# Flow convolution as three fp32r products, and a new order in ScalarE's slot

## The chip, the cores and the metric

One core of a Trainium2 chip runs the whole kernel. The metric is the device time of one execution in microseconds; an execution of the kernel before was also taken with the hardware profiler.

## The reference

Input x is (4, 64, 256, 256) in float32. The reference computes, per image:

```
xg = mean of x over channels; gx, gy = Sobel of xg
slope = sqrt(gx^2 + gy^2 + 1e-6); terrain = [xg, slope, gx/slope, gy/slope] tiled 64 times
h = lrelu(bn(conv1x1(terrain, tfp_w1)));  logits = conv1x1(h, tfp_w2)          # 8 directions
cur = logits
3 times:
    w = softmax(cur)
    d = lrelu(bn(conv3x3([w, logits], fuc_w1)))                                # 16 -> 32, the flow convolution
    cur = cur + conv1x1(d, fuc_w2)
final = softmax(cur); convergence = sigmoid(inflow(final)); entropy = -sum(final log final) / log 8
gully, ridge = halves of conv3x3(x, carver_w)                                  # 64 -> 128
out = x + conv1x1([x, convergence * gully, entropy * ridge], fusion_w)
```

All of it is float32. The kernel folds the fusion weights into the carver's, so that the main work is one 3x3 convolution of x with 128 outputs, scaled by the two maps.

## The kernel before, in words

The image is cut into 64 blocks of 16 rows (four images, `BPI` = 16 blocks each). Work is laid out by hand on a time line of slots (`class Schedule`): slot number s, and every stage of block b stands at a fixed offset plus 8b, so each residue of s modulo 8 always holds the same work (a few steps of a half image come once in 64 slots). Every engine runs `for s in S.slots()` through its own program with its steps in one fixed order, and semaphores tie the engines together. An engine executes in that order: a step that waits holds everything behind it.

**TensorE** in slot s (the loop at the end of `program`): `conv(s)` (line 1046), `turn(s + 1)` (1087), `turn_back(s - 1)` (1072), `hp(...)` (1010), then `main(s)` (1103) or, before slot 69, two products that keep it warm (1128); last `second_layers(s)` (1057). `main` is one product into PX (L1112), nine taps (L1118), three and two more (L1120 to L1122), all fp32r with 512 columns. `turn` transposes eight pixel rows of the softmax (WW) or of the logits (LW) into the bank TP (L1100). `conv` is the flow convolution: one f32 product of K1 with WT into the only bank CP (L1054), which the trace shows as two products. It waits for `wt_made` (WT is copied) and for `cp_read` (CP's former content is read).

**ScalarE** in slot s: the read of the second layers' bank into KT if there was a group in slot s - 1 (L739), then the three fp32r copies of a piece of x (XL L763, XH L764, XS L767), the upper half of the tile of the slot before into SZ (L774, named SU there), the copy of TP into WT for the next slot's convolution (L780), the read of HP (`read_hp`: FT L701, HD L708 and others), the exponential for the maps (IN, L786), then either the LC copy of CP (L796, for the convolution of the logits' half) or the Prelu of D (L801), and the exponential of the softmax (L805). LC copies come in slots 0 and 3 modulo 8, second-layer groups in slots 2, 5 and 7, pieces of x in slots 0, 1, 3, 4, 6 and 7.

**VectorE** in slot s: T (L896) and the sum in PX (L899) for the tile of the slot before, the end of a softmax (L908, L909), D from CP (L918), the logits' copy LE (L929) or the update of CUR (L945), the output half XO (L955), the start of a softmax (L969, L971), and in slots 7 and 0 the maps (L979 to L993). **GpSimd** adds chunks of x for the mean, normalises the softmax, makes its own three copies of each piece of x and lays out the rows WW and LW. **SyncE** issues the loop's transfers in one order (x, halos, maps, stores), each behind its waits; ScalarE's queue loads the weights at the start.

The offsets that matter here:

```
CONV_AT = {("lc", 0): 16, ("lc", 1): 19, (0, 0): 20, (0, 1): 21, (1, 0): 33, (1, 1): 34, (2, 0): 46, (2, 1): 47}
MAIN_AT = 69
GROUP_AT = {7: "logits", 2: (1, 2), 5: (0,)}
PIECE_AT = (-5, -4, -2, -1, 1, 2)
PIECE_NEED = (1, 2, 2, 3, 4, 4, 5, 5)
```

PIECE_AT counts from MAIN_AT; PIECE_NEED says which piece each of a block's eight tiles needs first.

Of the kernel before, what the change touches and what calls it, by code (L numbers as in the profile page):

```python
# [7 lines left out]
f32 = mybir.dt.float32  # L8
f32r = mybir.dt.float32r
ACT = mybir.ActivationFunctionType  # L10
ALU = mybir.AluOpType
AXX = mybir.AxisListType.X

P = 128
C = 64
# [4 lines left out]
BANK = 512  # L20
# [166 lines left out]
def program(nc, B, x, vec, tfp1, w2p, mask, fuc1, fuc2, carver, wfgr, wfx, ident, ce, out):  # L187
# [3 lines left out]
    with ctx:  # L191
        def sb(name, shape, dt=f32):
            return ctx.enter_context(nc.sbuf_tensor(name, shape, dt))
# [4 lines left out]
        def sem(name):  # L198
            return ctx.enter_context(nc.semaphore(name))
# [7 lines left out]
        ID = sb("ID", [P, P])  # L207
        T1 = sb("T1", [QPX * PARTS, 4, P], f32r)
        W2P = sb("W2P", [P, 4 * FL])
        K1 = sb("K1", [P, 2, P])  # L210
        K2 = sb("K2", [P, 4 * FL])
        GB = sb("GB", [P, 4])
        EPS = sb("EPS", [P, 1])
# [25 lines left out]
        HW = sb("HW", [P, 2, 2, CR * FL])  # L239
        CUR = sb("CUR", [P, 4, 2, CR * FL])  # L240
        LC = sb("LC", [P, 8, BANK])
        WT = sb("WT", [P, 2, BANK])
        D = sb("D", [P, 4, BANK])
        E = sb("E", [P, 2, 2, CR * FL])
        MX = sb("MX", [P, 2, 2 * CR])
# [21 lines left out]
        W1 = CBf[0:QPX * PARTS, 768:768 + 3 * C]  # L267
        MK = CBf[0:QPX * PARTS, 1024:1024 + 2 * 4 * P].rearrange("p (h k m) -> p h k m", h=2, k=4)
        MT = CBf[0:QPX * PARTS, 2048:2048 + 4 * P].rearrange("p (k m) -> p k m", k=4)
        LCf = LC[:].rearrange("p g n -> p (g n)")  # L270
        XCS = [XC[:]] + [LCf[:, k * CCH * W:(k + 1) * CCH * W].rearrange("p (c w) -> p c w", w=W) for k in range(2)]

# [24 lines left out]
        rows_done = {x: sem(f"rows{x}") for x in ("lw", 0, 1, 2, 3)}  # L297
        turned = sem("turned")
        wt_made = sem("wt_made")
        conv_made = sem("conv_made")  # L300
        cp_read = sem("cp_read")
        d_made = sem("d_made")
# [228 lines left out]
        def _(pool):  # L531
# [7 lines left out]
            for k in range(2):  # L539
# [2 lines left out]
                c.step(nc.gpsimd.tensor_tensor(GB[:, 2 * k + 1:2 * k + 2], b, GB[:, 2 * k:2 * k + 1], ALU.mult))  # L542
                c.step(nc.gpsimd.tensor_tensor(GB[:, 2 * k + 1:2 * k + 2], GB[:, 2 * k + 1:2 * k + 2], beta, ALU.add))

            w1, w1h, w1l = (W1[:, n * C:n * C + C] for n in range(3))
            for n in (32, 16, 8, 4, 2):
                c.step(nc.gpsimd.tensor_tensor(W1R[:, :, 0:n], W1R[:, :, 0:n], W1R[:, :, n:2 * n], ALU.add))
# [128 lines left out]
        @block.scalar  # L676
        def _(act):
            for dst, src in [(VEC[:], vec), (ID[:], ident), (MK, mask), (CW, carver), (WF, wfgr), (WFX, wfx),
                             (W2P[:], w2p), (K1[:], fuc1), (K2[:], fuc2)]:
                act.dma_start(dst, src).then_inc(weights_loaded, 16)  # L680
            for q in range(QPX * PARTS // 4):
                act.dma_start(W1R[4 * q:4 * q + 4].rearrange("p o r -> p (o r)"), tfp1).then_inc(weights_loaded, 16)
# [68 lines left out]
            for s in S.slots():  # L751
                if s - 1 in S.group:
                    read_group(s - 1)
                piece = S.piece_at(s)
                if piece is not None:
                    b, q = piece
                    if q % 3 == 0:
                        act.wait_ge(x_loaded[q // 3], x_count[b, q // 3])
                    if b > 0:
                        act.wait_ge(sums_made, (b - 1) * TPB + PIECE_FREE[q] + 1)  # L760
                    lines = slice(q * PSL, q * PSL + PSL)
                    above = max(1, q * PSL)
                    nc.scalar.activation(XL[C:P, lines], XF[:, lines], ACT.Copy).then_inc(hi_made, 1)  # L763
                    nc.scalar.activation(XH[C:P, above - 1:q * PSL + PSL - 1], XF[:, above:q * PSL + PSL],  # L764
                                         ACT.Copy).then_inc(hi_made, 1)
                    low = slice(max(2, q * PSL), q * PSL + PSL)
                    nc.scalar.activation(XS[C:P, low.start - 2:low.stop - 2], XF[:, low, 1:1 + W],  # L767
                                         ACT.Copy).then_inc(hi_made, 1)
                m = S.tile_at(s - 1)
                if m is not None:  # L770
                    act.wait_ge(summed, m + 1)
                    if m >= 2:
                        act.wait_ge(done, m - 1)
                    nc.scalar.activation(SU[:, m % 2], PX[m % 2][C:P, :], ACT.Copy).then_inc(upper_read, 1)  # L774
                if s + 1 in S.conv:
                    n = S.conv_no[S.conv[s + 1]]
                    act.wait_ge(turned, n)
                    if n > 2:
                        act.wait_ge(conv_made, n - 2)
                    nc.scalar.activation(WT[:, n % 2], TP[:], ACT.Copy).then_inc(wt_made, 1)  # L780
                if s in S.hp:
                    read_hp(s)
                b = S.block_at(s, MAPS_AT + 1)
                if b is not None:
                    act.wait_ge(inflow_made, b + 1)
                    nc.scalar.activation(IN[:, 3], IN[:, 0], ACT.Exp, scale=-1.0).then_inc(decay_made, 1)  # L786
                if s in S.conv:
                    kind, b, g = S.conv[s]
                    n = S.conv_no[kind, b, g]
                    if kind == "lc":  # L790
                        act.wait_ge(conv_made, n)
                        if b >= 4:
                            act.wait_ge(cp_read, S.conv_no[2, b - 4, g])
                        else:
                            act.wait_ge(mean_made, 1)
                        nc.scalar.activation(LC[:, (2 * b + g) % 8], CP[:], ACT.Identity, bias=GB[:, 3:4],  # L796
                                             scale=GB[:, 2:3]).then_inc(cp_read, 1)
                    else:
                        rn = S.round_no[kind, b, g]
                        act.wait_ge(cp_read, n)  # L800
                        nc.scalar.activation(D[:, rn % 4], D[:, rn % 4], ACT.Prelu, alpha=0.2).then_inc(d_made, 1)  # L801
                if s in S.soft:
                    n = S.soft_no[S.soft[s]]
                    act.wait_ge(exp_in, n)
                    nc.scalar.activation(E[:, n % 2], E[:, n % 2], ACT.Exp).then_inc(exp_out, 1)  # L805
                b = S.block_at(s, MAPS_AT)
                if b is not None:
                    act.wait_ge(rows_done[3], b + 2)
                    if b > 0:
                        act.wait_ge(mp_made, b)  # L810
                    nc.scalar.activation(by_pixel(LN[:]), own(3, b), ACT.Ln, bias=EPS[:]).then_inc(ln_done, 1)
                b = S.block_at(s, TERRAIN_AT)
                if b is not None:
                    j = b % BPI
                    act.wait_ge(feats_done, 2 * (b // BPI) + (1 if j < UNIT_ROWS[0][1] // CR else 2))
                    if b >= 2:
                        act.wait_ge(hp_made, S.hp_no["features", b - 2])
                    for col in range(2):
                        f = FEAT[:, :, col, j * CR:(j + 1) * CR]
                        dst = FP[:, b % 2].rearrange("p (h c) s -> p h c s", c=2)[:, :, col]  # L820
                        src = shifted(f, [[1, CR], [2 * H, 4]])
                        for dup in range(2):
                            got = nc.scalar.activation(dst[:, :, 8 * dup:8 * dup + 4].bitcast(f32r), src, ACT.Copy)
                        got.then_inc(feat_hi, 1)
                k = S.band_at(s, 9)
                if k is not None:
                    slope(k)

        @block.vector
        def _(dve):  # L830
# [54 lines left out]
            for s in S.slots():  # L885
# [25 lines left out]
                if s in S.conv and S.conv[s][0] != "lc":  # L911
# [4 lines left out]
                    if rn > 4:  # L916
                        dve.wait_ge(hp_made, taken_by[rn - 4])
                    nc.vector.scalar_tensor_tensor(D[:, rn % 4], CP[:], GB[:, 2:3], LC[:, (2 * b + g) % 8], ALU.mult,  # L918
                                                   ALU.add).then_inc(cp_read, 1)

                b = S.block_at(s, LOGITS_AT)
                if b is not None:
                    op_written(s)
# [76 lines left out]
        def _(pe):  # L1000
# [45 lines left out]
            def conv(s):  # L1046
                tile = S.conv.get(s)
                if tile is None:
                    return
                n = S.conv_no[tile]  # L1050
                pe.wait_ge(wt_made, n)
                if n > 1:
                    pe.wait_ge(cp_read, n - 1)
                nc.tensor.matmul(CP[:], K1[:, 1 if tile[0] == "lc" else 0, :], WT[:, n % 2], start=True,  # L1054
                                 stop=True).then_inc(conv_made, 1)

            def second_layers(s):

# [28 lines left out]
            def turn(s):  # L1087
                tile = S.conv.get(s)
                if tile is None:
                    return  # L1090
                kind, b, g = tile
                n = S.conv_no[tile]
                if n > 1:
                    pe.wait_ge(wt_made, n - 1)
                x_ = "lw" if kind == "lc" else kind
                pe.wait_ge(rows_done[x_], b + 1 + g)
                for w in range(4):
                    row = g * (CR // 2) + 2 * w
                    src = tile_of(x_)[:, b % 2, row:row + 4].rearrange("p h c k -> p (h c k)")
                    last = nc.tensor.transpose(TP[:, w * P:w * P + P], src, ID[:])  # L1100
                last.then_inc(turned, 1)
# [106 lines left out]
```

## Time and profile before

| | us |
|---|---|
| median of 3 runs | 3202.48 (3200.68 to 3206.90) |
| the profiled execution | 3195.51 |
| its span, first to last instruction | 3193.7 |
| busy: TensorE, VectorE, ScalarE, GpSimd | 2992.8 (94%), 2266.4 (71%), 2327.0 (73%), 2217.4 (69%) |
| granted TensorE clock, mean | 0.988 |

The profiled execution lies 7 below the median. A row of the trace has the start, the duration, the engine (PE is TensorE, DVE VectorE, ACT ScalarE), the line of the kernel, the operation and the tiles as output<-inputs. "[idle before <-releaser]" tells how long the engine stood idle and what ended that. Durations of instructions that follow each other can overlap, so starts are the safer thing to subtract.

### The profile page before, as it was taken

Reading aid. Unit: us, or ns where it says so; the run is one execution under the profiler, and the core shown is the slowest. Engines: PE = TensorE matmul, PEld = TensorE weight load, DVE = VectorE, ACT = ScalarE, POOL = GpSimd, SP = SyncE. Lnnn points to the kernel's source line nnn. Section 1 sums busy time; section 2 is a strip of 40 time slices with the busy share of each in tenths; the row PEclk is TensorE's granted clock in tenths of the full one; section 3 lists DMA queues with packets and bytes.
Section 4 is the critical chain, followed back from the end, with each engine's and each line's share of the span. In section 5 each row is a group of like instructions: output and inputs, shape, how many; then the busy total and the mean of one; then the engine's idle time right before and its main releaser. Section 6 shows DMA issues by size and latency. Waiting matters only on the chain.

```text
span 3193.7 us, 46844 instructions
## 1 busy us (share of the span) xinstructions
PE 2992.8 (94%) x13658; PEld 2061.4 (65%) x13658; DVE 2266.4 (71%) x3933; ACT 2327.0 (73%) x3951; POOL 2217.4 (69%) x3264
## 2 busy tenths in 40 slices
PE   1677999999999999999999999999999999999998
PEld 1334666666666666666666666666666666666676
DVE  5134777777777777777777777777777777777776
ACT  1356777778778777777777787777778777877664
POOL 3646777777777778677777777777776566656664
PEclk9799999999999999999999999999999999999999
DMA  5313555555555555555555555555554544554565
GB/s 152 104 52 90 132 135 131 124 131 137 136 120 135 137 130 127 134 131 137 132 130 124 132 137 140 123 133 131 131 116 101 121 102 110 116 117 106 115 140 108
DMA packets 282444, 394.35 MB, mean 123 GB/s; under 512 B 32416, under 2 KB 257296, under 8 KB 257520
## 3 DMA queue, kind: packets, MB, share of 16 engines
q1 hardware_dynamic: 280800, 388.82, 52.3%
q8 instruction: 113, 1.85, 0.3%
q10 hardware_dynamic: 1392, 2.55, 0.3%
q14 instruction: 139, 1.14, 0.1%
HBM read 278.84 MB, written 69.21 MB: 109 GB/s over the span
## 4 chain that ended last, share of the span: by engine, by line
PE 67%; ACT 11%; POOL 9%; issue 5%; DVE 3%; DMA 2%; SPq 2%; ACTq 0%; POOLq 0%; DVEq 0%
PE PP L1118 25%; PE CP L1054 10%; PE PP L1120 8%; PE TP L1100 5%; PE HP L1068 4%; PE PX L1112 3%; PE PP L1122 3%; PE PP L1121 3%; POOL XL L651 2%; ACT XS L767 2%; ACT XL L763 2%; PE HP L1064 1%; ACT SZ L774 1%; PE OP L1084 1%; ACT XH L764 1%
## 5 line engine op out<-in xcount | busy, mean ns | idle before, releaser
L1118 PE MATMUL PP<-XL,WA 128*128 128x512 f32 x4608 | 1167.1, 398 | 0.0
L1118 PEld LDWEIGHTS PP<-XL,WA 128*128 128x128 f32 x4608 | 874.7, 190 | 197.4 <-issue 1.0
L651 POOL TENSOR_TENSOR XL<-XO,XH 64x774 fp32r<-64x774 f32 x384 | 710.7, 1851 | 30.8
L623 POOL TENSOR_TENSOR E<-E,MX 128x256 f32<-128x256 f32 x256 | 162.3, 634 | 713.6 <-DVE MX L909 712.9
L1054 PE MATMUL CP<-WT,K 128*128 128x512 f32 x1024 | 555.3, 624 | 29.0 <-ACT LC L796 22.7
L896 DVE SCALAR_TENSOR_TENSOR T<-PP,cbias,CB 128x512 f32<-128x512 f32 x512 | 380.7, 744 | 273.7 <-PE PP L1122 273.0
L955 DVE TENSOR_TENSOR XO<-PX,SZ 64x512 f32<-64x512 f32 x512 | 350.2, 684 | 264.2 <-ACT SZ L774 258.3
L774 ACT ACTIVATE SZ<-PX 64x512 f32<-64x512 f32 x512 | 304.7, 595 | 296.6 <-DVE PX L899 289.6
L1120 PE MATMUL PP<-XH,WB 128*128 128x512 f32 x1536 | 444.5, 397 | 0.0
L899 DVE SCALAR_TENSOR_TENSOR PX<-PX,VEC,T 128x512 f32<-128x512 f32 x512 | 388.6, 759 | 18.1
L780 ACT ACTIVATE WT<-TP 128x512 f32<-128x512 f32 x512 | 306.3, 598 | 69.8 <-PE TP L1100 58.2
L1120 PEld LDWEIGHTS PP<-XH,WB 128*128 128x128 f32 x1536 | 290.9, 189 | 70.6
L649 POOL CAST XH<-XO 64x774 fp32r<-64x774 f32 x384 | 316.8, 825 | 27.3 <-PE PP L1122 25.7
L1100 PEld LDWEIGHTS TP<-ID,WW 128*128 128x128 f32 x1536 | 192.1, 142 | 221.3 <-issue 220.6
L763 ACT ACTIVATE XL<-XO 64x774 fp32r<-64x774 f32 x384 | 326.2, 849 | 9.7
L1054 PEld LDWEIGHTS CP<-WT,K 128*128 128x128 f32 x1024 | 171.8, 189 | 245.0 <-issue 211.0
L918 DVE SCALAR_TENSOR_TENSOR D<-CP,GB,LC 128x512 f32<-128x512 f32 x384 | 264.7, 689 | 79.2 <-PE CP L1054 78.1
L654 POOL CAST XS<-XO 64x768 fp32r<-64x768 f32 (+1 forms) x384 | 315.4, 821 | 0.0
L764 ACT ACTIVATE XH<-XO 64x774 fp32r<-64x774 f32 (+1 forms) x384 | 305.7, 796 | 0.0
L739 ACT ACTIVATE KT<-HP,VEC 128x512 f32<-128x512 f32 (+1 forms) x194 | 132.9, 685 | 225.6 <-PE HP L1068 180.9
L767 ACT ACTIVATE XS<-XO 64x768 fp32r<-64x768 f32 (+1 forms) x384 | 290.5, 756 | 0.0
L801 ACT ACTIVATE D<-D 128x512 f32<-128x512 f32 x384 | 241.1, 628 | 10.8 <-DVE D L918 2.4
(150 smaller groups left out, 4476.0 us busy)
## 6 DMA issues: line engine op xcount, KB each, us to landing
CB<-ce_maps SPq DMA_DIRECT2D x256, 512.0 KB, 6.6
XO<-in_x SPq DMA_DIRECT2D x120, 576.0 KB, 5.8
out<-XO SPq DMA_DIRECT2D x128, 512.0 KB, 4.4
XC<-in_x SPq DMA_DIRECT2D x112, 512.0 KB, 3.9
HW<-E SPq DMA_DIRECT2D x512, 56.0 KB, 1.9
HW<-E SPq DMA_DIRECT2D x512, 7.5 KB, 2.0
HL<-LE SPq DMA_DIRECT2D x128, 56.0 KB, 1.9
LC<-in_x SPq DMA_DIRECT2D x5, 1024.0 KB, 15.5
```

The source lines that it names most:

```text
L651: nc.gpsimd.tensor_tensor(XL[0:C, lines], XF[:, lines], XH[0:C, lines].bitcast(f32), ALU.subtract).then_inc(lo_made, 1)
L763: nc.scalar.activation(XL[C:P, lines], XF[:, lines], ACT.Copy).then_inc(hi_made, 1)
L764: nc.scalar.activation(XH[C:P, above - 1:q * PSL + PSL - 1], XF[:, above:q * PSL + PSL], ACT.Copy).then_inc(hi_made, 1)
L767: nc.scalar.activation(XS[C:P, low.start - 2:low.stop - 2], XF[:, low, 1:1 + W], ACT.Copy).then_inc(hi_made, 1)
L774: nc.scalar.activation(SU[:, m % 2], PX[m % 2][C:P, :], ACT.Copy).then_inc(upper_read, 1)
L896: nc.vector.scalar_tensor_tensor(T[:], PP[m % 2][:], cbias[:], maps, ALU.add, ALU.mult).then_inc(scaled, 1)
L899: nc.vector.scalar_tensor_tensor(PX[m % 2][:], PX[m % 2][:], VEC[:, 6:7], T[:], ALU.add, ALU.add).then_inc(summed, 1)
L955: nc.vector.tensor_tensor(dst, PX[m % 2][0:C, :], SU[:, m % 2], ALU.add).then_inc(done, 1)
L1054: nc.tensor.matmul(CP[:], K1[:, 1 if tile[0] == "lc" else 0, :], WT[:, n % 2], start=True, stop=True).then_inc(conv_made, 1)
L1100: last = nc.tensor.transpose(TP[:, w * P:w * P + P], src, ID[:])
L1118: nc.tensor.matmul(acc[:], WA[:, tap], XL[:, o + dr:o + dr + 2, dc:dc + W], start=(tap == 0), stop=False)
L1120: nc.tensor.matmul(acc[:], WB[:, dc], XH[:, o:o + 2, dc:dc + W], start=False, stop=False)
```

## The change

The flow convolution's operands are split in two fp32r parts each. K1 (the rounded weights) and K1L (what rounding left) are made once on GpSimd. WT is now the rounded copy of TP, and WL = TP - WT is a new instruction of VectorE for every convolution. `conv` multiplies K1 x WT, K1L x WT and K1 x WL into CP, with a new wait for WL ahead of the third; `turn` waits until WL has been read from TP. In ScalarE's slot WT, SZ and the read of HP move ahead of the copies of x. The scratch for DMA descriptors is set to 8192. In the diff below stand, in this order, the tiles, GpSimd's two instructions (K1F is where the loaded weights lie, in a part of CB that is free then), ScalarE's slot, VectorE's new instruction (behind D), TensorE's `conv`, its `turn`, and the launch.

```
-        K1 = sb("K1", [P, 2, P])
+        K1 = sb("K1", [P, 2, P], f32r)
+        K1L = sb("K1L", [P, 2, P], f32r)
...
-        WT = sb("WT", [P, 2, BANK])
+        WT = sb("WT", [P, 2, BANK], f32r)
+        WL = sb("WL", [P, 2, BANK], f32r)
...
+            c.step(nc.gpsimd.tensor_copy(K1[:], K1F))
+            c.step(nc.gpsimd.tensor_tensor(K1L[:], K1F, K1[:].bitcast(f32), ALU.subtract))
...
             for s in S.slots():
                 if s - 1 in S.group:
                     read_group(s - 1)
+                if s + 1 in S.conv:
+                    n = S.conv_no[S.conv[s + 1]]
+                    act.wait_ge(turned, n)
+                    if n > 2:
+                        act.wait_ge(conv_made, n - 2)
+                    nc.scalar.activation(WT[:, n % 2], TP[:], ACT.Copy).then_inc(wt_made, 1)
+                m = S.tile_at(s - 1)
+                if m is not None:
+                    act.wait_ge(summed, m + 1)
+                    if m >= 2:
+                        act.wait_ge(done, m - 1)
+                    nc.scalar.activation(SU[:, m % 2], PX[m % 2][C:P, :], ACT.Copy).then_inc(upper_read, 1)
+                if s in S.hp:
+                    read_hp(s)
                 piece = S.piece_at(s)
...
-                m = S.tile_at(s - 1)
...
-                if s + 1 in S.conv:
...
-                if s in S.hp:
-                    read_hp(s)
...
+                if s + 1 in S.conv:
+                    n = S.conv_no[S.conv[s + 1]]
+                    dve.wait_ge(wt_made, n)
+                    if n > 2:
+                        dve.wait_ge(conv_made, n - 2)
+                    nc.vector.tensor_tensor(WL[:, n % 2], TP[:], WT[:, n % 2].bitcast(f32), ALU.subtract).then_inc(wl_made, 1)
...
-                nc.tensor.matmul(CP[:], K1[:, 1 if tile[0] == "lc" else 0, :], WT[:, n % 2], start=True,
-                                 stop=True).then_inc(conv_made, 1)
+                nc.tensor.matmul(CP[:], K1[:, part], WT[:, n % 2], start=True, stop=False)
+                nc.tensor.matmul(CP[:], K1L[:, part], WT[:, n % 2], start=False, stop=False)
+                pe.wait_ge(wl_made, n)
+                nc.tensor.matmul(CP[:], K1[:, part], WL[:, n % 2], start=False, stop=True).then_inc(conv_made, 1)
...
                     pe.wait_ge(wt_made, n - 1)
+                    pe.wait_ge(wl_made, n - 1)
...
-    nc = bacc.Bacc("TRN2", target_bir_lowering=False, num_devices=1)
+    nc = bacc.Bacc("TRN2", target_bir_lowering=False, num_devices=1, dynamic_dma_scratch_size=8192)
```

## Rows read from the trace of the kernel before

**Rows 1.** Stretches, 1500 to 2000: busy time of each engine, granted clock, DMA.

```profile
1500.00:2000.00 500.00, 492.85 (x2270) 340.34 (x2270) 375.96 (x650) 388.76 (x662) 376.62 (x554) 1.00 0.57 132
```

The columns are the length, then TensorE's products, its weight loads, VectorE, ScalarE and GpSimd.

**Rows 2.** Waits, whole span: who waited for whom, total, times, longest.

```profile
PE CP L1054 <- ACT LC L796: 22.7, 68, 1.7
```

**Rows 3.** Chain that ended last, slots 4 and 5 of one block: start, length, what.

```profile
1515.07 2.10 PE PP L1118 x9
...
1518.34 0.86 PE CP L1054 x2
```

**Rows 4.** Timeline of TensorE: slot 3 (1507.40), slot 0 (1535.92), next slot 3.

```profile
1507.40 1.12 PE L1054 MATMUL CP<-WT,K 128*128 128x512 f32 x2
1508.36 0.60 PE L1100 MATMUL TP<-ID,WW 128*128 128x128 f32 x4
...
1513.30 1.10 PE L1054 MATMUL CP<-WT,K 128*128 128x512 f32 x2 [0.15 <-ACT LC L796]
...
1535.92 1.13 PE L1054 MATMUL CP<-WT,K 128*128 128x512 f32 x2
...
1541.71 1.02 PE L1054 MATMUL CP<-WT,K 128*128 128x512 f32 x2
...
1552.87 1.12 PE L1054 MATMUL CP<-WT,K 128*128 128x512 f32 x2
```

**Rows 5.** Timeline of ScalarE in slot 3.

```profile
1507.54 0.69 ACT L739 ACTIVATE KT<-HP,VEC 128x512 f32<-128x512 f32 x1 [2.14 <-PE HP L1068]
1508.25 0.85 ACT L763 ACTIVATE XL<-XO 64x774 fp32r<-64x774 f32 x1
1509.01 0.83 ACT L764 ACTIVATE XH<-XO 64x774 fp32r<-64x774 f32 x1
1509.75 0.83 ACT L767 ACTIVATE XS<-XO 64x768 fp32r<-64x768 f32 x1
1510.60 0.59 ACT L774 ACTIVATE SZ<-PX 64x512 f32<-64x512 f32 x1
1511.22 0.60 ACT L780 ACTIVATE WT<-TP 128x512 f32<-128x512 f32 x1
1511.71 0.77 ACT L708 ACTIVATE HD<-HP,GB 128x512 f32<-128x512 f32 x1
1512.37 0.78 ACT L796 ACTIVATE LC<-CP,GB 128x512 f32<-128x512 f32 x1
```

**Rows 6.** Timeline before slot 69, where WT waits for the turn.

```profile
179.92 0.60 PE L1100 MATMUL TP<-ID,WW 128*128 128x128 f32 x4
...
180.56 0.60 ACT L780 ACTIVATE WT<-TP 128x512 f32<-128x512 f32 x1 [0.81 <-PE TP L1100]
```

**Rows 7.** Timeline of ScalarE in slot 0, and the first copy of slot 1.

```profile
1536.77 0.85 ACT L763 ACTIVATE XL<-XO 64x774 fp32r<-64x774 f32 x1
...
1538.48 0.59 ACT L774 ACTIVATE SZ<-PX 64x512 f32<-64x512 f32 x1
...
1539.59 0.58 ACT L701 ACTIVATE FT<-HP 96x512 fp32r<-96x512 f32 x1
1540.07 0.23 ACT L786 ACTIVATE IN<-IN 128x32 f32<-128x32 f32 x1
1540.19 0.77 ACT L796 ACTIVATE LC<-CP,GB 128x512 f32<-128x512 f32 x1
1540.98 0.85 ACT L763 ACTIVATE XL<-XO 64x774 fp32r<-64x774 f32 x1
```

**Rows 8.** VectorE: timeline of slots 7 and 0, and the group of line 971.

```profile
1533.16 0.68 DVE L955 TENSOR_TENSOR XO<-PX,SZ 64x512 f32<-64x512 f32 x1 [0.34 <-ACT SZ L774]
...
1536.41 0.74 DVE L896 SCALAR_TENSOR_TENSOR T<-PP,cbias,CB 128x512 f32<-128x512 f32 x1
1537.18 0.76 DVE L899 SCALAR_TENSOR_TENSOR PX<-PX,VEC,T 128x512 f32<-128x512 f32 x1
```

```profile
L971 DVE TENSOR_TENSOR E<-CUR,MX 128x256 f32<-128x256 f32 x192 | 146.0, 760 | 6.6
```

In the group's row stand the total busy time, the mean in ns, and the idle time before it.

More of the change, by code:

```diff
@@ L269, in program @@
         MT = CBf[0:QPX * PARTS, 2048:2048 + 4 * P].rearrange("p (k m) -> p k m", k=4)
+        K1F = CBf[:, 2560:2560 + 2 * P].rearrange("p (v m) -> p v m", v=2)
         LCf = LC[:].rearrange("p g n -> p (g n)")
@@ L299, in program @@
         wt_made = sem("wt_made")
+        wl_made = sem("wl_made")
         conv_made = sem("conv_made")
@@ L678, in _ @@
             for dst, src in [(VEC[:], vec), (ID[:], ident), (MK, mask), (CW, carver), (WF, wfgr), (WFX, wfx),
-                             (W2P[:], w2p), (K1[:], fuc1), (K2[:], fuc2)]:
+                             (W2P[:], w2p), (K1F, fuc1), (K2[:], fuc2)]:
                 act.dma_start(dst, src).then_inc(weights_loaded, 16)
@@ L768, in _ @@
                                          ACT.Copy).then_inc(hi_made, 1)
-                m = S.tile_at(s - 1)
[L770 to L774, printed above, removed]
-                if s + 1 in S.conv:
[L776 to L780, printed above, removed]
-                if s in S.hp:
-                    read_hp(s)
                 b = S.block_at(s, MAPS_AT + 1)
@@ L1050, in conv @@
                 n = S.conv_no[tile]
+                part = 1 if tile[0] == "lc" else 0
                 pe.wait_ge(wt_made, n)
```

## The prediction

> **What bounds the kernel now.** All times are microseconds and "slot n" means every slot whose number leaves n when divided by 8; a block is eight slots. I read the stretches table first: between 1500 and 2000 TensorE is busy 492.85 of 500, ScalarE 388.76, VectorE 375.96 [rows 1]. So TensorE is nearly solid, and the others have about a fifth to a quarter left, on average. An average over eight unlike slots is not enough, so I then looked for the places where TensorE does wait. The table of waits names one: the flow convolution waits 68 times for ScalarE's LC copy (L796), 22.7 in all, 0.33 each [rows 2]. That is slot 3: the next convolution may not overwrite the bank CP before LC has left it. TensorE's starts of the convolution give the lengths: one block takes 1552.87 - 1507.40 = 45.47, slot 3 takes 1513.30 - 1507.40 = 5.90 and slot 0 takes 1541.71 - 1535.92 = 5.79 [rows 4]. Slots 3 and 0 are the two with an LC copy.
>
> In slot 3 ScalarE's own chain sets the end: KT starts 0.14 after the convolution, then XL, XH, XS, SZ, WT, HD and LC follow with no gap; LC starts 4.83 after KT, lasts 0.78, and the convolution of slot 4 starts 0.15 after its end [rows 4, 5]: 0.14 + 4.83 + 0.78 + 0.15 = 5.90. What the reader should see in those rows is which instruction fills the time in which TensorE is still at the convolution and the turn: the x copies, which wait for nothing TensorE is doing now. In slot 0 LC ends at 1540.96, 0.75 ahead of the next convolution [rows 4, 7]: there TensorE is the bound.
>
> **The change on TensorE.** Removed: two f32 products per convolution. Directly behind the main products they hold TensorE 0.86 [rows 3]; behind a second layer, as in slot 3, 0.96 from the first product to the turn (1507.40 to 1508.36) [rows 4]. Added: three fp32r products of the same 128x512. The nearest rows are the nine tap products, 2.10 for nine, 0.233 each [rows 3]; three are 0.70. So a convolution saves 0.16. Bounds: 0 (it costs as much as the old pair) and 0.16; I take 0.16, since shape, type and order are those of the taps. The three weight loads lie beside the products, as the taps' do; where TensorE comes from a wait or a second layer I leave the same 0.1 of the first load uncovered as now (0.96 against 0.86).
> The FP8 and Floating Point Precision page of the Trainium skill (TensorE Precision Notes) says that true FP32 takes four passes through the array; three at a quarter of the pair's 0.86 would be 0.65 and not 0.70. The trace's 0.233 for an fp32r product decides against it, and it would matter only where TensorE is the bound.
>
> **The added subtraction WL.** 512 times on VectorE, one input in PSUM and one in SBUF, 128x512. The nearest row is XO, with inputs in the same two places and as many columns, 0.68 [rows 8]. An upper bound is the subtraction E<-CUR,MX, both inputs in SBUF, half the columns, mean 0.76 [rows 8]: at that price for a column WL would take 1.5. I take 0.69, since place and columns are those of XO: 5.5 a block, 353 in all, so VectorE goes from 376 to some 430 busy of 500. It waits for WT, and behind it on VectorE stand LE, CUR and XO; those are wanted by TensorE a slot later, so up to a microsecond is covered. The third product waits for WL, but WL is made a slot ahead of it. Where VectorE is already full, slot 7 into slot 0, WL isn't free: the next T starts at 1536.41, 0.49 behind the convolution of slot 0. WL adds 0.69, the 0.34 wait for SZ goes, and the convolution itself comes 0.16 earlier, so T moves to 0.49 + 0.69 - 0.34 + 0.16 = 1.00, and the sum in PX is ready at 1.00 + 0.77 + 0.76 = 2.53 [rows 8].
>
> **The move on ScalarE.** This is the term that decides. WT now stands directly behind KT, and the x copies stand behind WT, SZ and the read of HP. WT needs the turn, which TensorE makes after the convolution: the turn starts at 0.96 - 0.16 = 0.80, and WT can start 0.64 after the turn's start, as it does where it really waits (179.92 to 180.56) [rows 6]. So WT starts at 1.44. KT is over at 0.14 + 0.71 = 0.85 [rows 5]. ScalarE now idles 0.6 in slot 3, where before it copied x. Then, by the starts and durations of [rows 5, 7]: WT 0.62, SZ 0.62, HD 0.79, XL 0.76, XH 0.74, XS 0.85; LC starts at 5.82, lasts 0.78, and 0.15 later TensorE goes on: slot 3 takes 6.75 in place of 5.90. TensorE alone would need 5.90 - 0.33 - 0.16 = 5.41, so the hold is 1.3.
> HD and LC are priced without overlap with what follows, because the order now alternates copies that move data between partition halves (x copies, SZ) with those that don't: XS to SZ takes 0.85 for an instruction of 0.83, SZ to WT 0.62 for 0.60, LC to XL 0.79 for 0.77, but XL to XH only 0.76 for 0.85 and WT to HD 0.49 for 0.60 [rows 5, 7].
>
> Slot 0: SZ starts when the sum is ready, 2.55; then SZ 0.62, FT 0.60, the three (here smaller) x copies 1.71, IN 0.12, LC 0.77 and 0.15 [rows 5, 7]: 6.52 in place of 5.79. TensorE alone needs 5.63. The other six slots hold 45.47 - 5.90 - 5.79 = 33.78 and carry no LC; they give back 0.16 each, less the 0.1 that slots 4 and 1 lose by starting after a hold: 0.8, so 33.0.
>
> **The sum.** 6.75 + 6.52 + 33.0 = 46.3 a block against 45.47: 0.8 more. Blocks with both main products and LC copies are those of slots 69 (line 42) to 523 (the second LC, line 33, in the last of 64 blocks), 57: 57 x 0.8 = 46. Once: K1 and K1L on GpSimd, 128x256 each, taken at the 0.76 of that shape on VectorE [rows 8], 1.5. Before slot 69 WL stands in each of 53 slots with a convolution: nothing if all of it lies beside halo transfers and chunk loads, 37 if none does. After slot 523 SZ stands ahead of the copies and the products are cheaper: a gain that the rows don't size. I take 0 for both ends together, as the ends are short of TensorE work and long of transfers that the change doesn't touch, and keep 10 on either side. The smaller descriptor scratch costs nothing: every transfer of the loop is issued by SyncE's or ScalarE's queue. The x loads on SyncE's queue that wait for the x copies (three slots ahead of their use) stay covered, though each copy ends up to 2.6 later. So +48: the profiled execution would go from 3195.5 to 3243 and the median, 7 above it, from 3202.5 to 3250.
>
> **Rivals.**
> *TensorE stays the bound (faster).* If LC ended by 5.4 in slot 3 and by 5.6 in slot 0, all eight convolutions would save 0.16 and the hold of 0.33 would go: 1.6 a block, 57 x 1.6 = 92, so 3111. For it: TensorE is busy 98.6% [rows 1]. Against it: ScalarE has no slack in slot 3 already [rows 2, 5], and nothing in the change takes an instruction off it. Chance 0.13.
> *The copies overlap in the new order too.* If every handover overlapped by the 0.09 of XL to XH, slot 3 would lose four times and slot 0 three times 0.09, 0.65 a block, 37 in all: 3213. The rows above speak against it, but none shows HD to XL or XS to LC themselves. Chance 0.20.
> The ScalarE: Activation LUTs page of the Trainium skill (What ACT_TABLE_LOAD costs) states that back-to-back ACTIVATEs overlap by about 93 ns, which is this case; here XL to XH and HD to LC agree, while XS to SZ, SZ to WT and LC to XL don't.
> *Three products are no cheaper than the pair.* Then the six slots give nothing back and WT comes 0.16 later: 1.0 a block more, 3305. Against it stands the taps' 0.233. Chance 0.07.
> The rest, 0.08, is for what I haven't seen, VectorE's lag growing above all: each 0.1 of WL beyond 0.69 lengthens slot 0 by 0.1, 6 in all, so WL at its bound of 1.5 gives 46 more, 3296.
>
> **The numbers.** Forecast 0.52 at 3250, from 3235 (half the doubted overlap, TensorE's lengths 0.1 shorter) to 3265. What a measurement of this kernel tells from no change is about 0.2%, 6.4. Slower: 0.52 + 0.13 of the overlap case + 0.07 + 0.06 = 0.78; same: 0.07 (the low end of the overlap case); faster: 0.15. The range leaves out the faster rival and the dear products and reaches from 3202 to 3285.
>
> **What would show it.** Right: ScalarE's waits for TP before WT grow from almost none in the steady stretch to several per block; TensorE's wait for LC grows from 22.7 to about 125 and shows in slot 0 as well; TensorE's share falls. The convolution has three products 0.23 apart; WL is 512 times 0.69. Wrong: LC ending ahead of the last tap products in slots 3 and 0, or WT starting before 1.4 behind the convolution.

## The result and the profile after

The changed kernel takes 3221.57 (median of five, 3216.62 to 3222.60) against 3202.88 before: a ratio of 1.0054 [1.0043, 1.0065], about 19 slower. The forecast was 3250, 47 slower. The sign and the wait were as forecast; the size was 2.5 times too large. The profiled executions say the same: 3195.51 before, 3216.62 after, with spans of 3193.7 and 3214.8.

The stretches table after, with the columns of [rows 1]:

```profile
1500.00:2000.00 500.00, 478.96 (x2352) 353.66 (x2351) 421.73 (x739) 397.87 (x661) 377.27 (x547) 1.00 0.56 130
```

TensorE falls from 492.85 [rows 1] to 478.96 of 500, at the same granted clock. Where it idles, the table of waits after says:

```profile
ACT WT L766 <- PE TP L1118: 340.7, 323, 6.5
...
DVE WL L933 <- ACT WT L766: 185.4, 210, 5.2
...
PE CP L1069 <- ACT LC L803: 97.5, 122, 3.6
```

ScalarE waits for the turn and VectorE, for WL, then waits for ScalarE; before, ScalarE's wait was 58.2 in 42. The last line answers to [rows 2]: 97.5 in 122 waits in place of 22.7 in 68. There are now two holds a block, one for each LC copy. TensorE's timeline after has both, and from the same kind of rows as [rows 4] come the lengths of the slots:

```profile
1503.14 0.50 PE L1069 MATMUL CP<-WT,K 128*128 128x512 f32 x1
...
1509.34 0.47 PE L1069 MATMUL CP<-WT,K 128*128 128x512 f32 x1 [0.17 <-ACT LC L803]
...
1520.30 0.51 PE L1069 MATMUL CP<-WT,K 128*128 128x512 f32 x1
...
1521.10 0.60 PE L1118 MATMUL TP<-ID,WW 128*128 128x128 f32 x4
...
1527.06 0.47 PE L1069 MATMUL CP<-WT,K 128*128 128x512 f32 x1 [1.18 <-ACT LC L803]
...
1531.74 0.39 PE L1069 MATMUL CP<-WT,K 128*128 128x512 f32 x1
1531.97 0.40 PE L1070 MATMUL CP<-WT,K1L 128*128 128x512 f32 x1
1532.20 0.40 PE L1072 MATMUL CP<-WL,K 128*128 128x512 f32 x1
1532.44 0.60 PE L1118 MATMUL TP<-ID,WW 128*128 128x128 f32 x4
...
1548.96 0.50 PE L1069 MATMUL CP<-WT,K 128*128 128x512 f32 x1
```

Slot 3 is 1527.06 - 1520.30 = 6.76, slot 0 is 1509.34 - 1503.14 = 6.20, and the block 1548.96 - 1503.14 = 45.82, so the other six slots hold 32.86. From the first product to the turn it is 1532.44 - 1531.74 = 0.70 behind the main products and 0.80 behind a second layer. ScalarE's timeline in slot 3 shows why the hold is there; it answers to [rows 5]:

```profile
1520.44 0.69 ACT L746 ACTIVATE KT<-HP,VEC 128x512 f32<-128x512 f32 x1 [2.07 <-PE HP L1085]
1521.74 0.60 ACT L766 ACTIVATE WT<-TP 128x512 fp32r<-128x512 f32 x1 [0.61 <-PE TP L1118]
1522.36 0.60 ACT L772 ACTIVATE SZ<-PX 64x512 f32<-64x512 f32 x1
1522.98 0.78 ACT L715 ACTIVATE HD<-HP,GB 128x512 f32<-128x512 f32 x1
1523.79 0.85 ACT L784 ACTIVATE XL<-XO 64x774 fp32r<-64x774 f32 x1
1524.54 0.83 ACT L785 ACTIVATE XH<-XO 64x774 fp32r<-64x774 f32 x1
1525.28 0.83 ACT L788 ACTIVATE XS<-XO 64x768 fp32r<-64x768 f32 x1
1526.14 0.78 ACT L803 ACTIVATE LC<-CP,GB 128x512 f32<-128x512 f32 x1
```

The reader should see the bracket of the second line: ScalarE idles 0.61 until the turn is made, where [rows 5] has XL directly behind KT. The three x copies now stand between that idle time and LC. LC ends at 1526.92 and TensorE goes on 0.14 later.

Slot 0 is where the forecast went wrong. VectorE's timeline from slot 7 into slot 0, and GpSimd's beside it:

```profile
1548.40 0.52 DVE L994 TENSOR_TENSOR IN<-IN 128x32 f32<-128x32 f32 x1
1548.95 0.73 DVE L995 TENSOR_TENSOR IN<-IN 128x32 f32<-128x32 f32 x1
1549.61 0.74 DVE L903 SCALAR_TENSOR_TENSOR T<-PP,cbias,CB 128x512 f32<-128x512 f32 x1
```

```profile
1547.01 1.85 POOL L658 TENSOR_TENSOR XL<-XO,XH 64x774 fp32r<-64x774 f32 x1
1548.82 0.82 POOL L661 CAST XS<-XO 64x768 fp32r<-64x768 f32 x1
```

T starts 1549.61 - 1548.96 = 0.65 behind the convolution; the forecast had 1.00. Ahead of it stand two adds of only 32 columns that take 0.52 and 0.73. The first ends at 1548.92, 0.06 behind GpSimd's subtraction (1547.01 + 1.85 = 1548.86); the second at 1549.68, 0.04 behind GpSimd's cast (1549.64). So each add ends with the instruction of GpSimd beside it. In the kernel before, the first of these adds ran from 1534.91 to 1535.72 and GpSimd's subtraction ended at 1535.67: it waited there too, only longer (0.81), and part of WL's 0.69 was hidden in that wait. The rows of the kernel before:

```profile
1534.91 0.81 DVE L980 TENSOR_TENSOR IN<-IN 128x32 f32<-128x32 f32 x1
```

```profile
1533.82 1.85 POOL L651 TENSOR_TENSOR XL<-XO,XH 64x774 fp32r<-64x774 f32 x1
```

Runs 4, 5, 9 and 10 below test this reading.

Over the whole run, from the first row of an LC copy in the main part to the last: 307.80 to 2939.14 before, 317.91 to 2959.26 after. The 21.1 between the spans are 10.1 ahead of that, 10.0 in it and 1.0 behind it.

### The profile page after: what moved, and what is told of

Same layout as the page of the kernel before. It is cut to its first block, busy times and chain, and to the rows that moved or that the text cites. A ratio compares the mean times of both kernels' runs of the same rounds, so it can differ in the third digit from the quotient of the medians.

```text
span 3214.8 us, 48892 instructions
## 1 busy us (share of the span) xinstructions
PE 2931.3 (91%) x14170; PEld 2150.6 (67%) x14170; DVE 2540.2 (79%) x4445; ACT 2373.8 (74%) x3951; POOL 2228.5 (69%) x3266
## 3 DMA queue, kind: packets, MB, share of 16 engines
q10 hardware_dynamic: 1392, 2.55, 0.3%
## 4 chain that ended last, share of the span: by engine, by line
PE 54%; DVE 13%; ACT 12%; issue 11%; POOL 6%; DMA 2%; SPq 1%; ACTq 0%; DVEq 0%; POOLq 0%
PE PP L1136 20%; PE PP L1138 7%; PE TP L1118 5%; PE CP L1069 4%; PE HP L1085 4%; DVE PX L906 3%; DVE T L903 3%; PE PX L1130 3%; PE CP L1070 3%; PE CP L1072 3%; ACT LC L803 2%; ACT XH L785 2%; PE PP L1140 2%; PE PP L1139 2%; ACT XL L784 2%
## 5 line engine op out<-in xcount | busy, mean ns | idle before, releaser
L766 ACT ACTIVATE WT<-TP 128x512 fp32r<-128x512 f32 x512 | 305.2, 596 | 348.3 <-PE TP L1118 340.7
L933 DVE TENSOR_TENSOR WL<-TP,WT 128x512 fp32r<-128x512 f32 x512 | 350.8, 685 | 185.5 <-ACT WT L766 185.4
L1069 PE MATMUL CP<-WT,K 128*128 128x512 f32 x512 | 234.8, 459 | 104.4 <-ACT LC L803 97.5
L1069 PEld LDWEIGHTS CP<-WT,K 128*128 128x128 f32 x512 | 96.6, 189 | 328.0 <-issue 310.3
```

The lines of the kernel that those rows point to most:

```text
L933: nc.vector.tensor_tensor(WL[:, n % 2], TP[:], WT[:, n % 2].bitcast(f32), ALU.subtract).then_inc(wl_made, 1)
L1069: nc.tensor.matmul(CP[:], K1[:, part], WT[:, n % 2], start=True, stop=False)
```

## The experiments

Each run is given by its ratio to the kernel before on the same chip, or by times worked out from its trace. The changed kernel's ratio is 1.0054.

**1. The order alone.** The kernel before, with its two f32 products, and only ScalarE's slot in the new order:

```
-                piece, SZ copy, WT, read_hp
+                WT, SZ copy, read_hp, piece
```

> The kernel before with the new order in ScalarE's slot alone (one f32 convolution, no WL). Theory A (the order makes ScalarE wait for the turn ahead of the x copies, and LC behind them holds TensorE): slot 3 takes 6.9 (the turn comes 0.16 later than in the changed kernel, where slot 3 takes 6.76), slot 0 about 6.2, the other six 33.8 as before; 46.9 a block against 45.5, so about 80 us slower than before: 3280, ratio 1.025. Theory B (the loss is WL on VectorE, the order is harmless): within 0.3% of before, 3195 to 3210.

3266.77, ratio 1.0199 [1.0184, 1.0214]. TensorE's timeline:

```profile
1490.46 1.12 PE L1054 MATMUL CP<-WT,K 128*128 128x512 f32 x2
1497.37 1.10 PE L1054 MATMUL CP<-WT,K 128*128 128x512 f32 x2 [1.17 <-ACT LC L796]
...
1537.37 1.12 PE L1054 MATMUL CP<-WT,K 128*128 128x512 f32 x2
```

Slot 3 is 6.91 and the block 46.91. The order is the loss, and without the cheaper products it would be more than three times what the whole change lost. Slot 0 is 6.21 here, with no WL at all, but by another way: WT starts 1.60 behind the convolution, as the turn comes later behind the dearer pair, and SZ stands behind WT at 2.22.

**2. The products alone.** The changed kernel with ScalarE's slot in the old order:

```
-                WT, SZ copy, read_hp, piece
+                piece, SZ copy, WT, read_hp
```

> The changed kernel with the old order in ScalarE's slot (copies of x ahead of WT). Theory A: slot 3's LC chain is back at 5.9, but WT and so WL now come behind the copies, and VectorE, which executes in order, stands waiting for WT with CUR, XO and the next T behind it, so the delay passes to later slots: slower than the changed kernel, by 1 to 4 us a block, 3280 to 3450. Theory B: no difference from the changed kernel beyond 0.3%, 3212 to 3232. If the delay is covered after all: the pure gain of the products, 45.5 - 0.9 a block, 3150.

3564.33, ratio 1.1132 [1.1113, 1.1151]: slower than any of the expectations. The table of waits of this kernel:

```profile
DVE WL L933 <- ACT WT L787: 712.5, 382, 6.3
```

VectorE stands at WL until ScalarE has copied x, and everything behind WL on VectorE stands with it. So the two parts belong together: the third product needs WL, and WL needs an early WT. The order is what WL costs.

**3. LC ahead of the x copies.** The changed kernel, with the LC copy moved up:

```
                 read_hp(s)
+                if s in S.conv and S.conv[s][0] == "lc": LC copy
                 piece: XL, XH, XS
-                (LC copy behind IN's exponential)
```

> The changed kernel with the LC copy moved ahead of the copies of x (KT, WT, SZ, HP, LC, then x). Theory A: LC ends about 4.5 after the convolution's start, so TensorE is no longer held in slots 3 and 0 and saves 0.16 for each convolution: about 44.0 a block in place of 45.8, 100 us less than the changed kernel, 3120. Theory B (VectorE's lag holds the slots): as the changed kernel within 0.3%, 3212 to 3232.

3167.22, ratio 0.9891 [0.9877, 0.9906]: the sign turns. The wait for LC is gone and slot 3 is 5.42, where the prediction gave TensorE alone 5.41, so the hold is shown to be LC's place behind the copies. Most regular blocks are 44.2 to 44.8 long, the last nine 45.7; the expectation had 44.0, and 47 more off the total. Other waits came up. One is VectorE's:

```profile
DVE IN L1006 <- ACT IN L804: 56.6, 64, 1.6
```

IN's exponential still stood behind the copies. VectorE waits for it, and in the last nine blocks the second layers of slot 2 wait 1.23 for the Prelu:

```profile
2542.99 1.06 PE L1088 MATMUL HP<-D,K 128*32 128x512 f32 x8 [1.23 <-ACT D L811]
```

In the blocks before those slot 2 waits for GpSimd instead (see run 6).

**4. No WL.** The changed kernel without WL: the third product takes WT in WL's place, so the low part of the convolution's input is left out of the result.

```
-                    nc.vector.tensor_tensor(WL[:, n % 2], TP[:], WT[:, n % 2].bitcast(f32), ALU.subtract)
...
-                nc.tensor.matmul(CP[:], K1[:, part], WL[:, n % 2], start=False, stop=True)
+                nc.tensor.matmul(CP[:], K1[:, part], WT[:, n % 2], start=False, stop=True)
```

> The changed kernel without WL: the third product takes WT again, so the low part of the convolution's input is left out. Theory A: slot 3 stays at 6.76, slot 0 gets about 0.2 shorter as the sum in PX is ready earlier, and the first tile starts some 10 us earlier as the chain before slot 69 loses WL: 20 us less than the changed kernel, 3200. Theory B: the whole loss goes and the cheaper products show, 3110 to 3150.

3208.97, ratio 1.0014 [1.0003, 1.0024], but not where it was expected. The block is 45.84 and slot 0 is 6.21, as with WL; slot 0 got no shorter. In this trace the first maps add starts 0.61 earlier in GpSimd's subtraction than with WL (0.78 behind its start in place of 1.39), lasts 1.11 in place of 0.52, and again ends 0.04 behind it (1542.90 and 1542.86):

```profile
1541.79 1.11 DVE L987 TENSOR_TENSOR IN<-IN 128x32 f32<-128x32 f32 x1
```

```profile
1541.01 1.85 POOL L658 TENSOR_TENSOR XL<-XO,XH 64x774 fp32r<-64x774 f32 x1
```

The 0.69 in slot 7 is absorbed in full. What WL does cost lies in the start: the first tap product starts at 313.76 before, 324.67 after, 319.78 here and 318.03 with the order alone. Of the 10.9, WL is 4.9 and the order 4.3.

**5. WL twice.** The changed kernel, with the same subtraction once more into a tile that nobody reads:

```
+                    nc.vector.tensor_tensor(WD[:], TP[:], WT[:, n % 2].bitcast(f32), ALU.subtract)
                     nc.vector.tensor_tensor(WL[:, n % 2], TP[:], WT[:, n % 2].bitcast(f32), ALU.subtract)
```

> The changed kernel with WL's subtraction made a second time, into a tile that nobody reads: 512 more of 0.69 on VectorE. A (WL is hidden in slot 0 only as far as VectorE's maps add waits for GpSimd's subtraction anyway, about 0.5 after its start): L994 would start 0.69 later, at about 0.2 behind the end of GpSimd's XL, and last less, so T moves by 0.3 to 0.4 and slot 0 grows by as much: 57 times 0.35 is 20, and some 5 at the start as for the first WL: 3245. B (VectorE time is free in this kernel): under 5 more, 3222 to 3227. C (WL is nowhere hidden in slot 0): 0.69 more a block, 40 to 45 in all, 3265.

3295.31, ratio 1.0275 [1.0251, 1.0299]: 74 over the changed kernel, more than any of the three cases. The first subtraction was free in a regular block; the second costs 1.25, nearly twice its own length: slot 0 is 1553.11 - 1545.66 = 7.45, where the changed kernel has 6.20. VectorE's timeline, and GpSimd's:

```profile
1545.71 0.69 DVE L998 TENSOR_TENSOR IN<-IN 128x32 f32<-128x32 f32 x1
1546.43 1.21 DVE L999 TENSOR_TENSOR IN<-IN 128x32 f32<-128x32 f32 x1
1547.56 0.74 DVE L904 SCALAR_TENSOR_TENSOR T<-PP,cbias,CB 128x512 f32<-128x512 f32 x1
```

```profile
1545.53 0.82 POOL L662 CAST XS<-XO 64x768 fp32r<-64x768 f32 x1
1546.31 1.27 POOL L605 TENSOR_TENSOR XC<-XC 128x512 f32<-128x512 f32 x1
```

Both adds slipped by one instruction of GpSimd: the first now ends with the cast (1546.40 and 1546.35), the second with the add behind it (1547.64 and 1547.58), which lasts 1.27. T is at 1.90. Of the 1.25 by which T moved, 0.61 is the later start of the first add, and 0.64 is that the two adds last longer. The expectation had the first add free of GpSimd once its subtraction was over; it was not, as the next instruction of GpSimd had already begun.

**6. XL ahead of WT.** The changed kernel with one x copy in ScalarE's idle stretch:

```
+                XL copy
                 WT, SZ copy, read_hp
                 XH, XS copies
-                (XL ahead of XH)
```

> The changed kernel with only the XL copy moved back ahead of WT, into the stretch in which ScalarE waits for the turn. A (the hold is ScalarE's serial chain in slots 3 and 0, and the idle 0.6 ahead of WT is what lengthened it): in slot 3 XL ends at 1.62, WT starts 0.18 later than now and the chain loses 0.76, so slot 3 goes from 6.76 to about 6.2; in slot 0 XL fits ahead of SZ, so slot 0 goes from 6.20 to about 5.65. 1.1 a block less, 57 times 1.1 is 63: 3160. B (another wait takes its place, VectorE's maps in slot 0 or the Prelu D): half of that, 3190. C (the chain isn't what holds the convolution): no change, 3222.

3187.12, ratio 0.9943 [0.9921, 0.9965]. Slot 3 is 6.31 and slot 0 is 5.64, as the chain has it (6.2 and 5.65). But slot 2, about 6.0 in the changed kernel, is 6.3 to 6.5 in most blocks, so most blocks are 45.2 to 45.4 long and not 44.7. Theory A holds for the chain, B for the total. What slot 2 waits for stands in TensorE's timeline, at the turn of the logits' rows LW, which GpSimd lays out:

```profile
1503.90 0.63 PE L1120 MATMUL TP<-ID,LW 128*128 128x128 f32 x4 [0.39 <-POOL LW L597]
```

GpSimd's last add into a chunk of x starts at 2324.55. In the nine regular blocks after that this wait is gone, slot 2 is 5.92, and the block is 44.7, as A had it. So slot 2 is held by GpSimd while it still adds chunks. That the adds themselves make it late is read from these blocks alone; no run takes them out.

**7. LC early in the kernel before.** The kernel before with LC directly behind the x copies:

```
                 piece: XL, XH, XS
+                LC copy
                 SZ copy, WT, read_hp
```

> The kernel before with LC directly behind the x copies, ahead of SZ, WT and the read of HP. A (in slot 3 the convolution of slot 4 waits 0.33 for LC and for nothing else): slot 3 goes from 5.90 to 5.57, slot 0 stays, period 45.14; 57 times 0.33 is 19: 3184. B (SZ, WT and HD, now 0.78 later in slots 3 and 0, hold someone else): no gain or a loss, 3200 or more.

3223.03, ratio 1.0051 [1.0031, 1.0072]: slower, B. The hold does go: slot 3 is 5.58 (A said 5.57). But slot 5 grows from 6.15 to 6.73, where TensorE now waits for the Prelu:

```profile
1531.98 1.05 PE L1071 MATMUL HP<-D,K 128*32 128x512 f32 x4 [0.45 <-ACT D L804]
```

SZ came 0.78 later in slot 3, and two slots on T comes 1.63 behind the convolution where it came 0.87 before. The E subtraction ahead of T, two inputs in SBUF and 128x256, takes 1.21 beside GpSimd's subtraction. It takes 1.48 there in the kernel before too, so its length isn't what is new. VectorE was late first: in slot 3 XO waits 1.83 for SZ in place of 1.03, in slot 4 T stands 0.56 behind the convolution in place of 0.12 ahead of it, and GpSimd, which waits for VectorE's reciprocal there, starts 0.68 later behind the convolution.

**8. Everything ahead of the x copies.** As run 3, with IN's exponential and the Prelu D moved up as well:

```
                 read_hp(s)
+                IN's exponential, LC copy or Prelu D
                 piece: XL, XH, XS
```

> The changed kernel with the x copies behind everything that a slot's other engines wait for: order KT, WT, SZ, read of HP, IN's exponential, LC or Prelu D, x copies. A (what e3_lc_first still lost, a period of 44.5 to 44.8 against 43.9 of TensorE alone, is VectorE waiting for IN's exponential behind the copies and then the Prelu): slots 2 and 1 lose their wait, period about 44.1, 57 times 0.5 less than e3_lc_first: 3140. B (the wait in slot 2 is VectorE's own load and not the order on ScalarE): as e3_lc_first, 3167. C (the copies, now last, make KT or the next taps late): over 3180.

3144.30, ratio 0.9812 [0.9792, 0.9831]. VectorE no longer waits for IN. The total is that of A, but the way to it isn't. In the last nine blocks the wait for the Prelu is gone and the block is 44.1 in place of 45.7, as A had it; that is 15 of the 20 gained on run 3 between the first LC copy of the main part and the last. The other regular blocks are no shorter than in run 3, 44.5 in the mean in both, as B had it: there slot 2 waits for GpSimd's LW in both kernels.

**9. The maps' two adds as one reduction.** The changed kernel, with the three sums of the inflow added by one instruction with one input:

```
-                    c.step(nc.vector.tensor_tensor(IN[:, 0], IN[:, 0], IN[:, 1], ALU.add))
-                    nc.vector.tensor_tensor(IN[:, 0], IN[:, 0], IN[:, 2], ALU.add)
+                    nc.vector.tensor_reduce(IN[:, 5], IN[:, 0:3].rearrange("p k c r -> p c r k"), AXX, ALU.add)
```

> The changed kernel with the two adds of the maps' inflow (three sums of 128x32 added one after the other, each with two inputs in SBUF) made by one reduction with one input. A (in slot 0 VectorE's adds last as long as GpSimd's instruction beside them, 0.52 and 0.73 for 32 elements, and T comes 0.65 behind the convolution for that): the reduction takes about 0.33, as the three ahead of it, also beside GpSimd's subtraction; T starts at 0.20, when the taps are done, SZ 0.45 earlier, slot 0 goes from 6.20 to 5.75, period 45.37: 57 times 0.45 is 26, 3196. B (a reduction is held as the adds are, or T waits for something else): no change, 3222.

3209.61, ratio 1.0019 [1.0009, 1.0029]. VectorE's timeline, GpSimd's, and ScalarE's, all around the convolution of slot 0 at 1550.60:

```profile
1550.04 0.27 DVE L994 TENSOR_REDUCE IN<-IN 128x32 f32<-128x96 f32 x1
1550.22 0.74 DVE L903 SCALAR_TENSOR_TENSOR T<-PP,cbias,CB 128x512 f32<-128x512 f32 x1
```

```profile
1548.65 1.84 POOL L658 TENSOR_TENSOR XL<-XO,XH 64x774 fp32r<-64x774 f32 x1
```

```profile
1552.03 0.60 ACT L766 ACTIVATE WT<-TP 128x512 fp32r<-128x512 f32 x1
1552.66 0.60 ACT L772 ACTIVATE SZ<-PX 64x512 f32<-64x512 f32 x1
```

The reduction lies beside GpSimd's subtraction (1548.65 to 1550.49) and is over in 0.27, where the adds were held. T moves 1.03, from 0.65 behind the convolution to 0.38 ahead of it. But slot 0 is only 0.16 shorter, 6.04: SZ now stands directly behind WT, and WT can't start before 1.43, when the turn is done. That is the floor of slot 0 in this order; T's 0.65 had cost 0.15. Slot 2 grows by 0.12 in many blocks, so the block is 45.6 to 45.8. Of the 8.9 between the two spans 6.0 lie behind the last LC copy.

**10. WL twice, with the reduction.**

```
+                    nc.vector.tensor_tensor(WD[:], TP[:], WT[:, n % 2].bitcast(f32), ALU.subtract)
...
+                    nc.vector.tensor_reduce(IN[:, 5], IN[:, 0:3].rearrange("p k c r -> p c r k"), AXX, ALU.add)
```

> The kernel of e5_wl_twice (WL's subtraction made twice, 3295, 74 over the changed kernel) with the one reduction of e9_maps_reduce. A (of the 74 most was VectorE's adds falling beside longer instructions of GpSimd: the second add 1.21 beside its 1.27): T in slot 0 starts at 0.48, so slot 0 is 0.28 longer than in e9_maps_reduce, 16 in the main stretch and some 5 at the start: 3217, about 20 over e9_maps_reduce. B (each 0.69 of VectorE ahead of T counts in full): 40 to 45 over e9_maps_reduce. C (it was neither: as in e5): 74 over e9_maps_reduce.

3232.44, ratio 1.0090 [1.0073, 1.0107]: 23 over run 9, where the same extra subtraction cost 74 with the two adds. From the first tap product to the last LC copy it costs 12 in place of 66 (2642.3 - 2630.1, 2700.2 - 2634.6). The 23 is near the 20 of A; its way to it was not so, as slot 0 keeps its floor of 6.04 and as much of the cost lies in the start (11.6). T moves by 0.60, from 0.38 ahead of the convolution to 0.22 behind it, where it moved by 1.25 in run 5: without the adds the subtraction costs T its own time and no more. Slot 0 doesn't feel these 0.60, because the reduction has left that much room ahead of SZ. So of the 51 that the reduction saves, part is the lengthening of the adds (0.64 a block in run 5) and part is that room; the runs don't part them further.

**11 and 12. Run 8 with the reduction, and XL in the idle stretch as well.**

```
 (run 8)
+                    nc.vector.tensor_reduce(IN[:, 5], IN[:, 0:3].rearrange("p k c r -> p c r k"), AXX, ALU.add)
 (and, in run 12)
+                XL copy
                 WT, SZ copy, read_hp, IN's exponential, LC copy or Prelu D
                 XH, XS copies
```

> The kernel of e8_lc_and_in_first (3144, period 44.38, of which slot 0 is 5.88 and slot 2 6.25) with the one reduction. A: T in slot 0 no longer waits for VectorE's adds, slot 0 goes to 5.64; 57 times 0.24 is 14: 3130. B (slot 0 is held by something else there): 3144.

> As e11_all_first_reduce, but with the XL copy in the stretch in which ScalarE waits for the turn, ahead of WT; XH and XS stay last. A (the copies at the end of a slot make the next slot's KT and Prelu late, which is what slot 2 still loses): slot 2 goes from 6.25 to about 6.0, 57 times 0.25 is 14: 3116. B (WT, 0.2 later in every slot with XL, makes T's sum and SZ later and gives it back): 3130 or more.

Run 11: 3138.30, ratio 0.9800 [0.9785, 0.9815], the fastest of all; run 12: 3142.29, ratio 0.9808 [0.9793, 0.9823]. Slot 0 of run 11 is 5.87, as in run 8 (5.88), so B: with LC moved up, slot 0 isn't held by T. In run 12 slot 0 is 5.64: 0.23 gained, and given back in slots 1 and 2 (in some blocks in slot 2 alone, 6.47 against 6.24), B again. In the last nine blocks, where GpSimd adds no chunks, the 0.23 stays (43.85 against 44.08). These two and run 8 can't be told apart by their intervals. Their stretches, here run 11's, are not at TensorE's limit yet, and the wait that is left in slot 2 of most blocks is the one for GpSimd's LW (39 waits, 20.0 in all, between 317 and 2400):

```profile
1500.00:2000.00 500.00, 487.17 (x2396) 363.47 (x2396) 422.96 (x741) 404.79 (x676) 391.18 (x572) 1.00 0.57 135
```

## Why the prediction was off

**What held.** The three products cost 0.70 and 0.80, as forecast. WL takes 685 ns, forecast 0.69. TensorE's wait for LC grew to 97.5, forecast about 125, and shows in slot 0 as well. WT starts 1521.74 - 1520.30 = 1.44 behind the convolution, forecast 1.44; LC starts at 5.84, forecast 5.82; slot 3 is 6.76, forecast 6.75. The rival of overlapping copies fell: HD starts 0.62 behind SZ, XL 0.81 behind HD and LC 0.86 behind XS, each at least the length of the one ahead.
The ScalarE: Activation LUTs page of the Trainium skill (What ACT_TABLE_LOAD costs) gives about 93 ns of overlap for back-to-back ACTIVATEs; XL to XH (0.75 for 0.85) agrees, these three handovers don't, and the measurement decides. The other rivals fell too: TensorE isn't the bound of the changed kernel, and three products are cheaper than the pair. That the time lies nearer the overlap rival's 3213 than the forecast's 3250 is chance, as its mechanism isn't in the rows.

**The step that failed** is the one that put T of slot 0 at 0.49 + 0.69 - 0.34 + 0.16 = 1.00, and slot 0 with it at 6.52. It added WL's 0.69 to VectorE's chain as if each instruction kept its length. It doesn't: the maps adds end with GpSimd's instructions, and T stood at 0.65 (run 4: the same T and slot 0 without WL). Of the sum 0.49 + 0.16 is what came; 0.69 - 0.34 came to nothing. WL doesn't push GpSimd either, which starts that work on VectorE's reciprocal (1545.10), ahead of WL (1545.94). SZ started at 2.21, not 2.55, and slot 0 took 6.20. This is 0.32 a block. The row that could have warned was there, though not among the rows shown: an add of 32 columns that took 0.81. The bound for WL's length that the forecast kept, 1.5, looked at the wrong instruction: it wasn't WL that was held but what came behind it.

**Sizes beside it.** The other six slots gave back 0.92 and not 0.8, as 33.78 - 32.86 shows. With the 0.32 of slot 0, the period grew by 0.34 to 0.35 and not by 0.8: some 22 over the 49 regular blocks.
The forecast multiplied by 57 as if all blocks were alike. Six of them, one in eight, carry ScalarE's table loads and a reciprocal on VectorE as well, and they got shorter, five by 1.63 to 1.71 and one by 0.64: 9.0 in all, where the forecast had six times 0.8 on the other side. It is the order that does it: over two LC copies at such a place the kernel before takes 50.06, which is 4.56 over its regular 45.50; the order alone (run 1) 48.62, only 1.72 over its own 46.90; the changed kernel 48.38, 2.55 over 45.83. That SZ and WT there no longer stand behind the x copies is what the traces show beside it; it wasn't tried by itself.
The ends were taken at 0, within 10. The start cost 10.1 to 10.9, of which run 4 gives WL 4.9 and run 1 the order 4.3; the rest is near the 1.5 of K1 and K1L. So: 46 forecast in the blocks, less 22 in regular blocks, less 14 in the six, is about 10, as measured; with 10 at the start and 1 at the end, 21 between the spans. The terms that were too dear and the start that was put at nothing offset each other in part, and that too is chance.

## What to carry to other kernels

An operation moved ahead on an in-order engine is paid by what it makes wait: here the early WT put an idle 0.6 and three copies ahead of LC, and moving what no engine waits for in that slot (the copies) to its end turned the same products from 0.5% slower into almost 2% faster (run 8).
A small add with two SBUF inputs on VectorE was priced here by GpSimd's instruction beside it, not by its columns; look for it where a row of few columns takes long, and make it a reduction with one input before pricing what stands ahead of it.
Multiply a period only by the blocks that look like it, and read the irregular ones and the ends by themselves.

## What the hardware showed

VectorE's adds of two tiles in SBUF end 0.04 to 0.06 behind a GpSimd instruction in the six pairs above, after 0.52 to 1.21 for 32 columns, and in each pair GpSimd's instruction had started first; a reduction of the same data, one input, took 0.27 in the midst of GpSimd's subtraction of 1.84. So the time added on VectorE cost 0 (WL, run 4) or 1.25 (WL again, run 5) for the same 0.69, by where the adds fell.
ScalarE's handovers are as regular: in the changed kernel, from 1000 to 2000, XL to XH starts 0.09 ahead of the end (129 times), but SZ to HD, HD to XL and XS to LC start 0.02 to 0.03 behind it (medians of 87, 65 and 22). That the difference lies in moving data between partition halves is the prediction's reading; no run tries it by itself.
The SBUF — State Buffer page of the Trainium skill (Who interferes with whom) states that a VectorE instruction with two SBUF inputs contends with a GpSimd instruction that reads SBUF. It states too that the port pair they share is an exclusive lock, that issue order decides who blocks, and that a reduction never contends on trn2. The adds of run 5 (0.69 and 1.21, behind a GpSimd instruction that had started) and the reduction of run 9 (0.27) agree.
